# Inverse width transform of an FNO stage: two of four 128-column units as whole-array matmuls instead of one

### Which function is being tuned?

```python
def _spectral_conv(x, w):                       # x: (128, 32, 64, 64), w: (32, 32, 20, 20)
    x_ft = jnp.fft.rfft2(x, norm='ortho')
    out = jnp.einsum('bixy,ioxy->boxy', x_ft[:, :, :M1, :M2], w.astype(x_ft.dtype))
    out_ft = jnp.zeros((B, w.shape[1], H, W // 2 + 1), dtype=x_ft.dtype)
    out_ft = out_ft.at[:, :, :M1, :M2].set(out)
    return jnp.fft.irfft2(out_ft, s=(H, W), norm='ortho')

x = coords @ fc0_w + fc0_b
for sw, cw, cb in layers:                       # four of them
    x1 = _spectral_conv(x, sw)
    x2 = jnp.einsum('bchw,oc->bohw', x, cw) + cb[None, :, None, None]
    x = gelu(x1 + x2)
...                                             # fc1, gelu, fc2, then the token block
```

### What does the change do?

A unit more of each bank (s = 1) is computed as one matmul of 104 x 128 on 128 columns, and the small matmuls run for s = 2 and 3 only. The first unit alone starts the bank, as before.

```diff
                     def image(turn):
                         for b0 in range(0, J, 2):
-                            for s in range(1, 4):
+                            for s in range(2, 4):
                                 for bb in range(2):
                                     im = bb ^ turn
                                     r = slice(HALF * im, HALF * im + KR)
...
                     for b, ps in enumerate(banks):
-                        n0 = H * cl + 16 * b
-                        pe.matmul(ps[:, 0:P], V[0:HALF + KR, n0:n0 + 4, :].rearrange("p n c -> p (n c)"),
-                                  inv_w[0:HALF + KR, :], start=True, stop=True, skip_group_check=True)
+                        for s in range(2):
+                            n0 = H * cl + 16 * b + 4 * s
+                            pe.matmul(ps[:, P * s:P * s + P], V[0:HALF + KR, n0:n0 + 4, :].rearrange("p n c -> p (n c)"),
+                                      inv_w[0:HALF + KR, :], start=s == 0, stop=True, skip_group_check=True)
                     image(0).then_inc(first_images, 1)
```

### What did one profiled run look like?

How to read it: one execution, slowest core, us unless ns; L and a number is a source line. 1 busy time by engine, 2 the same in 40 slices (tenths; PEclk the granted TensorE clock), 3 DMA queues, 4 the chain that set the end, 5 groups by cost and what they waited for, 6 DMA issues and landing times. The chain is left out here.

```text
span 5633.2 us, 246742 instructions
## 1 busy us (share of the span) xinstructions
PE 5007.5 (89%) x108973; PEld 3694.9 (66%) x108973; DVE 2697.8 (48%) x4297; ACT 2152.7 (38%) x4294; POOL 22.4 (0%) x18
## 2 busy tenths in 40 slices
PE   7998999899989998999999899989997787888888
PEld 6885788588758876886688678858874434343343
DVE  4442444244424443543344344424442857667583
ACT  2224222422242234223322332242223847465563
POOL 0000000000000000000000000000000000000000
PEclk9999999899999999999999999999998998989898
DMA  2111112021111111111111111202101000000000
GB/s 38 18 15 16 22 15 26 6 30 18 15 17 21 15 16 17 20 15 16 19 18 15 16 22 15 25 7 33 15 4 26 1 1 9 1 8 1 5 1 5
DMA packets 454236, 84.70 MB, mean 15 GB/s; under 512 B 438156, under 2 KB 452252, under 8 KB 453020
## 3 DMA queue, kind: packets, MB, share of 16 engines
q1 hardware_dynamic: 450156, 67.77, 10.4%
q10 hardware_dynamic: 2992, 0.54, 0.1%
HBM read 64.06 MB, written 4.23 MB: 12 GB/s over the span
## 5 line engine op out<-in xcount | busy, mean ns | idle before, releaser
L977 ACT ACTIVATE x_X<-ga 128x512 f32<-128x512 f32 x1024 | 529.4, 603 | 1251.1 <-PE ga L565 1251.1
L806 DVE COPY V<-ev 104x512 f32<-104x512 f32 x608 | 411.2, 690 | 660.6 <-PE ev L536 503.0
L565 PEld LDWEIGHTS ga<-inv_w,V 40*64 40x64 f32 x24576 | 414.1, 137 | 252.9 <-issue 222.7
L977 ACT ACTIVATE V<-ga 104x512 f32<-104x512 f32 x416 | 248.5, 597 | 813.4 <-PE ga L536 599.2
L806 DVE COPY x_T<-ev 128x512 f32<-128x512 f32 x576 | 373.8, 685 | 374.7 <-PE ev L599 372.2
L806 DVE COPY D<-ev 128x512 f32<-128x512 f32 x576 | 366.1, 684 | 272.2 <-PE ev L510 267.6
L565 PE MATMUL ga<-inv_w,V 40*64 40x64 f32 x24576 | 486.6, 225 | 10.1 <-issue 10.0
L611 PE MATMUL ev<-dft_consts,x_T 128*64 128x80 f32 x12288 | 458.8, 233 | 40.0 <-ACT x_T L977 25.2
L536 PEld LDWEIGHTS ev<-inv_h,D 40*64 40x64 f32 (+1 forms) x15360 | 400.9, 127 | 122.5 <-issue 113.4
L536 PE MATMUL ev<-inv_h,D 40*40 40x64 f32 (+1 forms) x15360 | 459.8, 224 | 22.4 <-issue 11.8
L611 PEld LDWEIGHTS ev<-dft_consts,x_T 128*64 128x64 f32 x12288 | 439.2, 137 | 59.8 <-issue 58.5
(11 more groups left out here) (226 smaller groups left out, 7625.4 us busy)
## 6 DMA issues: line engine op xcount, KB each, us to landing
mix_w<-in_sw SPq DMA_DIRECT2D x128, 400.0 KB
px<-in_coords SPq DMA_DIRECT2D x144, 48.0 KB
maps<-Y SPq DMA_DIRECT2D x128, 16.0 KB
raw<-maps SPq DMA_DIRECT2D x8, 256.0 KB, 3.3
out<-out_t SPq DMA_DIRECT2D x8, 256.0 KB, 3.6
w<-in_w SPq DMA_DIRECT2D x3, 512.0 KB, 6.4
dft_consts<-in_dft ACTq DMA_DIRECT2D x1, 274.0 KB
pw_w<-in_cw ACTq DMA_DIRECT2D x16, 4.0 KB
```

What stands on the lines that cost most here:

```text
L565: last = pe.matmul(banks[b0 + bb][HALF * half:HALF * half + HALF, col:col + HALF], V[r, n0:n0 + 2, :].rearrange("p n c -> p (n c)"), inv_w ...
L806: dve.tensor_copy(dst, src).then_inc(ev_taken, 1)
L977: act.activation(dst, src, f, **more).then_inc(ga_taken, 1)
```

### How fast was the old version?

| what | value |
|---|---|
| time, median of 3 runs | 5654.5 us (5631.48 to 5665.83) |
| the profiled execution's own time | 5634.95 us |
| its span | 5633.2 us |
| TensorE (PE) busy | 5007.5 us, 89% |
| weight loads (PEld) busy | 3694.9 us, 66% |
| VectorE (DVE) busy | 2697.8 us, 48% |
| ScalarE (ACT) busy | 2152.7 us, 38% |
| mean granted TensorE clock | 0.951 |

### What was predicted before the run?

The prediction took TensorE to bound the kernel until 4300 us. A net +0.51 us in each of 256 slots gave +130 us, less 10 us given back: 5654.5 + 130 - 10, about 5775 us, range 5735 to 5805 us.

### Did it help?

Slower: a run takes 2.0% more time than it did.

The kernel after took 5771.0 us (median of four runs, 5745.6 to 5781.8), beside 5646.2 us of the kernel before in the same comparison: a ratio of 1.020, 95% interval 1.017 to 1.023. It is slower by 125 us. The forecast was 5775 us.

The account below looks back on a forecast made before the run.

Parts of the forecast that it names:

- The bound: Until 4300 us TensorE bounds the kernel, busy for 970 to 974 us of each 1060 us stretch.
- The added term: Per slot on TensorE, four more whole-array matmuls add 1.08 us; about 276 us for another 2048 whole-array records.
- The removed term: Per slot, 16 small records fewer in each of two images, 32 x 17.9 = 573 ns less on TensorE.
- The give-back: Longer slots hide some TensorE waits for ScalarE and fewer records trim gaps marked issue; 10 us taken off.
- The way to the other side: Dropping 6144 TensorE records halves idle gaps, longer matmuls cover eviction waits: near 5590 us; faster by over 1%: 0.02.
- the plain reading of the prediction: On TensorE the whole array is the dearer form: a unit costs 270 ns, against 143 ns as four small matmuls.

### Why was the prediction right, and where its terms were off?

**The outcome and its main cause.** The forecast was 5775 us, slower, and 5771 us were measured, a ratio of 1.020 (1.017 to 1.023). The main cause is the price of the whole-array form on the engine that bounds the FNO. A slot gained four whole-array matmuls, and its whole-array stage went from 0.987 to 1.880 us, +0.893; it lost 16 small records in each of its two rounds of small matmuls (one round per image), which went from 0.86 to 0.625 us, -0.467 together. The net is +0.43 us in each of 256 slots, 109 us of the 125 measured (the interval of the ratio spans 98 to 130 us).

**The bound.** That TensorE bounds the FNO held: its busy time rose by 118 us, those of VectorE and ScalarE stayed, and the span rose by 128 us.

**The added term was too large.** The prediction took 1.08 us for four added whole-array matmuls, the whole stage of one slot in the timeline. That stage holds a fixed part: its last record is followed after 0.205 us instead of 0.112, as the tile shape changes there, and in the slot that was read it also began behind another shape: such stages take 1.09 us and the median one 0.987. Adding to a stage that is already there costs only the marginal price, 8 records at 0.112 us each, measured as 0.893 us. Over 256 slots the term was 229 us and not 276.

**The removed term was too large, for the same reason.** It took 17.9 ns a record, 0.86 us over 48. The shorter image of 32 records takes 0.625 us, so a record is worth (0.858 - 0.625) / 16 = 14.6 ns, and the rest of an image is fixed. With that unit left out and nothing put in its place, an image took 0.625 us too. The term was 120 us and not 147. The two errors lean opposite ways, and the net was over by 21 us (130 against 109).

**The give-back did not come.** The prediction took off 10 us for waits that a longer slot would hide and for fewer gaps in issue. TensorE's gaps marked issue in the FNO did fall, from 127 to 114 us, but its waits for ScalarE rose, from 118 to 134 us. The last small matmul of this execution starts 131 us later than before, 23 us more than the slots' sum explains. They lie in the matmuls of the inverse height transform, which the change doesn't touch: 724 us from start to start where it was 700, and 1506 of their records start at the 1.2 GHz level of the clock where 809 did. Single executions of this kernel differ by 36 us, so this may be no part of the change, and its cause stays open. That the forecast came within 4 us of the measured time is luck: the added term was 48 us too large, the removed one 27 us too large, 16 us came on top of the slots where 10 us were taken off, and the kernel before took 5646.2 us in the comparison and not the 5654.5 us that the forecast started from.

**Why the form is dear.** The prediction had only that four small matmuls share the array well. What the whole-array form pays for is its weight load. With half the columns streamed through the added matmuls, the stage took 1.83 us instead of 1.88, and the loads still started every 0.11 us. With half the weight columns in the added matmuls, two of their loads followed each other after 0.055 us instead of 0.110. That kernel as a whole took 6099.0 us, 1.079 times the kernel before, as two tile shapes then alternated and each change between them cost about 0.2 us. A whole-array unit is two records with a load of 128 columns each, 223 ns; the four small matmuls of a unit, whose loads of 64 columns go to four places on the array side by side, cost 117 ns for their eight records. The Trainium skill, page "TensorE: Matmul & The Clock Gate", section "LDWEIGHTS (loading the stationary operand)", has a load cost that goes with the weight's columns and not with its rows; an estimate by its formula is 107 ns for 128 columns and 53 ns for 64. The 111 to 112 ns and 55 ns of these traces agree for the columns; no run here changed the rows alone.

**Not the place.** With the second whole-array matmul of each bank moved behind the pointwise matmuls the kernel took 5839 us, 1.027 times the kernel before. So the loss doesn't come from what the added matmuls hold up where they stand; parted in two stages the whole-array matmuls even cost more, 2.08 us a slot instead of 1.88.

**The way to the other side was real, but elsewhere.** The prediction asked whether dropping 6144 of TensorE's records could shorten its idle gaps enough to pay the price back. The change got 13 us of that, in the gaps marked issue. With all units as small matmuls, which drops the whole-array form altogether, the busy time of the inverse transform fell by 103 us, but the gaps marked issue rose from 127 to 295 us, and the kernel took 5785 us, 1.0175 times before. With three small units and none on the whole array those gaps were 195 us. So the plain reading of the prediction, that the whole-array form is the dearer one, holds for adding one to the one that was there. It does not hold for taking away the last one: the whole-array unit at the head of a slot uses four instructions where the small form uses 16, and by this reading it leaves the queue that brings the instructions time to catch up. That the gaps are waits for instructions rests on where they end: with small matmuls only, 138 of 154 gaps within a run of them ended 1.2 to 1.6 us after a packet of instructions landed. No run changed the arrival of instructions by itself, so that link is well supported but not isolated, and why the granted clock was lower in some of the runs stays open.

### What carries over to other kernels?

Price a matmul that is added to or taken from a run of its kind by the distance between two starts inside the run, not by the run divided by its count: the ends of a run hold the fixed cost of a change of tile shape. Compare two forms of the same product by weight columns to load per record and by how many tiles work side by side, and also by instructions: where small tiles were packed so densely that 256 instructions lasted only 2.2 us, TensorE stood idle in gaps marked issue, and the kernel that kept one unit of the dearer form, with fewer instructions, was the faster one (5688.8 us against 5785.2). Keep matmuls of one tile shape together.

### What did the runs show of the hardware that was not expected?

- Instructions of TensorE arrive in packets of 16384 bytes; in the FNO 99 in 100 of them start 3.3 us or more behind the one before. In the kernel with only small matmuls, 138 of 154 gaps in the midst of a small run end 1.2 to 1.6 us after a packet landed. The Trainium skill, page "Runtime: NRT & Kernel Launch", section "Instruction fetch mechanics", has blocks of 16 KiB with 256 instructions, and the traces agree (16384 bytes, some 245 to 280 instructions by the growth of the bytes); it also has the fetch hidden behind the slower issue, and there the measurement differs, if the gaps are read rightly: in runs of 48 and 64 records the small form issues a load or a matmul every 8.5 to 9 ns, and TensorE stood still for 143.6 us within it.
- A change of tile shape between loads of 104 rows with 128 and with 64 columns puts their starts 0.31 us apart, where 0.11 us is the distance within a shape; alternating them took a stage from 1.88 to 3.02 us and the kernel to 1.079 times before.
- The weight load of 128 columns sets the pace of whole-array float32 matmuls of 64 or 128 streamed columns: 111 to 112 ns a record, two records a matmul.
